# The inverse DFT along H as two row tiles of even and odd frequencies

## What was changed

The rows of the inverse along H are ordered by frequency, the 64 even ones before the 64 odd ones. For h and its mirror 64 - h the cosines of the even frequencies agree and those of the odd ones differ in sign (the sines the other way round), so each half needs only 64 output columns: one matmul of 64 rows for the even half and one for the odd half, in different row tiles and different PSUM banks. Eight channels make a step, with two banks each and four such pairs in turn. ScalarE copies the odd half to SBUF; VectorE adds and subtracts the halves into `V`, and GpSimd does the sine part of every second step, for which ScalarE copies the even sines too. The inverse along W waits for the cosines before its first product and for the sines before its second. As the frequencies are reordered, the edge update's mirrored addition is split in two.

```diff
@@ -28,7 +28,7 @@
 HM_1, HM_2 = slice(0, CB), slice(CB, 2 * CB)
 PAR_COLS, HPAR_COLS = 9, 5
 
-CONST_SHAPES = [("dft_w", P), ("dft_h", P), ("idft_h", P), ("idft_w_sum", P), ("idft_w_diff", P), ("identity", P),
+CONST_SHAPES = [("dft_w", P), ("dft_h", P), ("idft_h", HALF), ("idft_w_sum", P), ("idft_w_diff", P), ("identity", P),
                 ("edge_a", CB), ("edge_lower", CB), ("edge_upper", CB), ("sign", W_COLS), ("hartley_gain", 2 * CB),
                 ("par_mul0", PAR_COLS), ("par_add0", PAR_COLS), ("par_mul", PAR_COLS), ("par_add", PAR_COLS),
                 ("hpar_mul", HPAR_COLS), ("hpar_add", HPAR_COLS), ("gain0", 2), ("mirror", 2)]
@@ -53,7 +53,21 @@
 N_STEP = (NLAYER + 1) * N_G
 N_TILE = 3 * N_COMPLEX + 2 * N_G
 N_B = 3 * N_G
-N_C = CB // 4
+
+C_CH = 8
+N_C = CB // C_CH
+POOL_C = [j for j in range(1, N_C - 1, 2)]
+
+
+def c_sine_engine(j):
+    return 1 if j in POOL_C else 0
+
+
+def c_sines(j, e):
+    return sum(c_sine_engine(i) == e for i in range(j + 1))
+
+
+HF = np.array(list(range(0, H, 2)) + list(range(1, H, 2)))
 POS = np.array([0, HALF] + list(range(1, HALF)))
 RING = 8
 MLP_BANKS = 5
@@ -164,8 +178,11 @@
     c_h = cos(np.outer(k65, n))
     c_h[[0, 64]] *= 0.5
     s_h = sin(np.outer(k63, n))
-    m["dft_h"] = np.vstack([c_h, s_h])
-    m["idft_h"] = np.hstack([cos(np.outer(n, k65)), sin(np.outer(n, k63))])
+
+    m["dft_h"] = np.vstack([c_h, s_h])[:, HF]
+    even, odds = HF[:HALF], HF[HALF:]
+    m["idft_h"] = np.vstack([np.hstack([cos(np.outer(even, n[0:33])), sin(np.outer(even, n[1:32]))]),
+                             np.hstack([cos(np.outer(odds, n[0:32])), sin(np.outer(odds, n[1:33]))])])
 
     edge = cos(np.outer(POS[:2], n))
     c_w, s_w = 2 * cos(np.outer(k63, n)), 2 * sin(np.outer(k63, n))
@@ -227,6 +244,10 @@
 
         O1t = sb("O1", [P, 2 * 3 * 4 * P])
         O1 = [O1t[:, i * 12 * P:(i + 1) * 12 * P].rearrange("p (t n) -> p t n", n=4 * P) for i in range(2)]
+
+        odd_h = [O1t[:, i * C_CH * HALF:(i + 1) * C_CH * HALF].rearrange("p (h c) -> p h c", c=C_CH) for i in range(4)]
+        even_s = [O1t[:, (4 * HALF + 31 * i) * C_CH:(4 * HALF + 31 * (i + 1)) * C_CH].rearrange("p (h c) -> p h c", c=C_CH)
+                  for i in range(2)]
         ring_own = sb("ring_own", [P, 4 * 8 * CB])
         rows_out = [t[:, 8 * i * CB:8 * (i + 1) * CB].rearrange("p (h c) -> p h c", c=CB)
                     for t in (O1t, ring_own) for i in range(4)]
@@ -265,7 +286,8 @@
         upper_added = sem("upper_added")
         edge_step, edge_done = sem("edge_step"), sem("edge_done")
         t_done, t_taken = sem("t_done"), [sem("t_taken_act"), sem("t_taken_dve")]
-        c_done, c_taken = sem("c_done"), [sem("c_taken_act"), sem("c_taken_dve")]
+        c_done, c_kept = sem("c_done"), sem("c_kept")
+        c_cosines_joined, c_sines_joined = sem("c_cosines_joined"), [sem("c_sines_joined_dve"), sem("c_sines_joined_pool")]
         d_done, odd_ready, rows_ready = sem("d_done"), sem("odd_ready"), sem("rows_ready")
         stored = [sem(f"stored{r}") for r in range(RING)]
 
@@ -285,7 +307,8 @@
             return bank[:, 6 if q == T_EDGE else T_BANKS[t_place(q) % len(T_BANKS)], :]
 
         def c_bank(j):
-            return bank[:, (6, 7, 3, 4)[j % 4], :]
+
+            return [bank[:, b, :].rearrange("p (c h) -> p h c", h=HALF) for b in ((6, 7), (3, 4), (5, 0), (1, 2))[j % 4]]
 
         def d_banks(k):
             return [bank[:, 2 * (k % 3) + t, :] for t in range(2)]
@@ -309,10 +332,6 @@
             p, n = GROUPS[g]
             o = (St[:, p * P:(p + n) * P], St[:, (p + n) * P:min(p + 2 * n, KW) * P], part_b(g))[i]
             copy(o, b_bank(j)[:, 0:o.shape[1]]).then_inc(b_taken[e], 1)
-
-        def take_c(copy, j, e):
-            copy(V[:, :, 4 * j:4 * j + 4],
-                 c_bank(j).rearrange("p (c h) -> p h c", h=P)).then_inc(c_taken[e], 1)
 
         def take_turn(copy, q, e):
             g, t = T_TILES[q]
@@ -336,6 +355,11 @@
                     copy(ZT[HALF:P, P - CB:CB, im + n - 1], part[HALF:P, :, 1, 0])
                     last = copy(ZT[:, P - CB:CB, im + n:im + 2 * n - 1], part[:, :, 1, 1:n])
             last.then_inc(t_taken[e], 1)
+
+        def join_sines(eng, v, even, odds):
+            q = HALF // 2
+            eng.tensor_tensor(v[:, HALF + 1:HALF + q, :], even, odds[:, q:HALF - 1, :], ALU.add)
+            return eng.tensor_tensor(v[:, HALF + q + 1:, :][:, ::-1, :], odds[:, q:HALF - 1, :], even, ALU.subtract)
 
         def fold(eng, k, u, shared=False):
             if shared or k == LOAD_OF.index(LOAD_OF[k]):
@@ -486,6 +510,9 @@
                     for i in range(AHEAD, N_G):
                         take_difference(u, i)
                     pool.wait_ge(mlp_taken, u * N_TILE + N_TILE)
+                    for i, j in enumerate(POOL_C):
+                        pool.wait_ge(c_kept, u * N_C + (j + 1))
+                        join_sines(pool, V[:, :, C_CH * j:C_CH * (j + 1)], even_s[i % 2], odd_h[j % 4]).then_inc(c_sines_joined[1], 1)
 
         @block.tensor
         def _(pe):
@@ -707,29 +734,38 @@
                     last.then_inc(t_done, 1)
                 for j in range(N_C):
 
-                    needed = {0: T_EDGE, 1: T_EDGE + 2, 2: T_EDGE + 3, 3: T_EDGE + 4, (P - CB) // 4: N_TT - 1}.get(j)
+                    needed = {0: T_EDGE + 2, 1: T_EDGE + 4, 2: T_EDGE + 6, 3: N_TT - 1}.get(j)
                     if needed is not None:
                         for e in range(2):
                             pe.wait_ge(t_taken[e], u * t_copies(N_TT - 1, e) + t_copies(needed, e))
-                    if j >= 4:
-                        pe.wait_ge(c_taken[j % 2], u * (N_C // 2) + ((j - 4) // 2 + 1))
-                    for i in range(4):
-                        last = mm(c_bank(j)[:, i * P:(i + 1) * P], ZT[:, 4 * j + i, :], mat["idft_h"],
-                                  start=True, stop=True)
+                    else:
+                        pe.wait_ge(c_cosines_joined, u * N_C + (j - 3))
+                        e = c_sine_engine(j - 4)
+                        pe.wait_ge(c_sines_joined[e], u * c_sines(N_C - 1, e) + c_sines(j - 4, e))
+                    pe.nop(nofuse=True)
+                    for i in range(C_CH):
+                        for r in range(2):
+                            last = mm(c_bank(j)[r][:, :, i], ZT[r * HALF:(r + 1) * HALF, C_CH * j + i, :],
+                                      mat["idft_h"][r * HALF:(r + 1) * HALF], start=True, stop=True)
                     last.then_inc(c_done, 1)
-                for e in range(2):
-                    pe.wait_ge(c_taken[e], (u + 1) * (N_C // 2))
+                pe.wait_ge(c_cosines_joined, (u + 1) * N_C)
                 for k in range(NCHUNK):
                     if k >= 3:
                         pe.wait_ge(rows_ready, u * NCHUNK + (k - 2 + DRAINED))
                     even, odds = d_banks(k)
                     h0, n = 4 * k, min(4, NSUM - 4 * k)
                     s = 1 if n == 1 or k == 0 else 0
+                    if k == 0:
+
+                        mm(even[:, 0:n * CB], mat["idft_w_sum"], V[:, 0:n, :], start=True, stop=True)
+                        for e in range(2):
+                            pe.wait_ge(c_sines_joined[e], (u + 1) * c_sines(N_C - 1, e))
                     if n > s:
-                        mm(odds[:, s * CB:n * CB], mat["idft_w_diff"], V[:, HALF + h0 + s:HALF + h0 + n, :],
-                           start=True, stop=True)
-                    mm(even[:, 0:n * CB], mat["idft_w_sum"], V[:, h0:h0 + n, :], start=True,
-                       stop=True).then_inc(d_done, 1)
+                        last = mm(odds[:, s * CB:n * CB], mat["idft_w_diff"], V[:, HALF + h0 + s:HALF + h0 + n, :],
+                                  start=True, stop=True)
+                    if k:
+                        last = mm(even[:, 0:n * CB], mat["idft_w_sum"], V[:, h0:h0 + n, :], start=True, stop=True)
+                    last.then_inc(d_done, 1)
 
             pe.wait_ge(const_loaded, 16)
             pe.wait_ge(zeros_set, 2)
@@ -794,9 +830,14 @@
                         if t_engine(q) == 0:
                             act.wait_ge(t_done, u * N_TT + (q + 1))
                             take_turn(copy, q, 0)
-                    for j in range(0, N_C, 2):
+                    for j in range(N_C):
                         act.wait_ge(c_done, u * N_C + (j + 1))
-                        take_c(copy, j, 0)
+                        (even, odds), v, q = c_bank(j), V[:, :, C_CH * j:C_CH * (j + 1)], HALF // 2
+                        copy(v[:, q, :], even[:, q, :])
+                        copy(v[:, HALF + q, :], odds[:, HALF - 1, :])
+                        if j in POOL_C:
+                            copy(even_s[POOL_C.index(j) % 2], even[:, q + 1:, :])
+                        copy(odd_h[j % 4], odds).then_inc(c_kept, 1)
                     for k in range(NCHUNK - 1):
                         act.wait_ge(d_done, u * NCHUNK + (k + 1))
                         if k >= 2:
```

(17 more changed lines are left out.)

## The computation

```python
for w1, b1, w2, b2 in layers_0_to_2:          # complex weights, as pairs
    xs = rfft2(x, axes=(1, 2))
    o1r = relu(xr @ w1[0] - xi @ w1[1] + b1[0])
    o1i = relu(xi @ w1[0] + xr @ w1[1] + b1[1])
    o2r = o1r @ w2[0] - o1i @ w2[1] + b2[0]
    o2i = o1i @ w2[0] + o1r @ w2[1] + b2[1]
    x = irfft2(softshrink(o2r, 0.01) + 1j * softshrink(o2i, 0.01)) + x
f = fft2(x); Xh = (f.real - f.imag)[:, :, :W // 2 + 1]
o2 = relu(Xh @ w1 + b1) @ w2 + b2
x = ifft2(softshrink(o2, 0.01)).real + x
```

## Baseline

| what | value |
|---|---|
| time, median of 3 (lowest to highest) | 5298.26 us (5298.1 to 5298.46) |
| the profiled execution: its time, its span | 5297.84 us, 5295.9 us |
| busy: TensorE matmul, TensorE load, VectorE, ScalarE, GpSimd | 97%, 60%, 61%, 35%, 52% |
| granted clock of TensorE | 0.999 |
| chain that ended last: TensorE, of it line 717 | 96%, 6% |
| line 717: matmul passes, load passes | 3072, 3072 |
| ScalarE's copy of one bank, 128x512, to `V` | 0.60 us |
| VectorE's copy of one bank, 128x512, to `V` | 0.69 us |

### Its profile

One profiled execution on the slowest core, in us unless ns is written; L12 is line 12 of the kernel. 1 busy time (PEld: TensorE's weight loads), 2 busy tenths in 40 slices (PEclk: granted clock), 3 DMA queues, 4 the chain that ended last, 5 costly groups with the idle time before them and its releaser, 6 DMA issues.

```text
span 5295.9 us, 123771 instructions
## 1 busy us (share of the span) xinstructions
PE 5137.3 (97%) x45296; PEld 3199.9 (60%) x45296; DVE 3227.0 (61%) x5565; ACT 1877.8 (35%) x3570; POOL 2749.1 (52%) x2166
## 2 busy tenths in 40 slices
PE   6999999999999999999999999999999999999999
PEld 4565565755657466575665756657566575664755
DVE  5575655656566565665655656566565655656556
ACT  2242332424325243242432424324243342433424
POOL 3826628265381753817438174481744717347183
PEclk9999999999999999999999999999999999999999
DMA  4022140221402214022140321403123130231403
GB/s 109 14 70 53 26 103 14 70 53 26 106 11 70 53 26 106 12 74 48 32 100 13 75 45 35 97 15 87 31 49 83 23 93 17 62 70 26 102 5 73
DMA packets 599838, 288.18 MB, mean 54 GB/s; under 512 B 567920, under 2 KB 574576, under 8 KB 599280
## 3 DMA queue, kind: packets, MB, share of 16 engines
q1 hardware_dynamic: 599280, 280.38, 23.0%
HBM read 128.53 MB, written 100.66 MB: 43 GB/s over the span
## 4 chain that ended last, share of the span: by engine, by line
PE 96%; DVE 2%; issue 1%; ACT 1%; DMA 0%; SPq 0%; POOL 0%; DVEq 0%; ACTq 0%; POOLq 0%
PE bank L525 58%; PE bank L502 7%; PE bank L717 6%; PE bank L516 4%; PE bank L646 4%; PE bank L652 4%; PE bank L731 3%; PE bank L729 3%; PE bank L706 3%; PE bank L519 2%; DVE S L816 1%; DVE S L814 1%; ACT O L772 0%; DMA T<-x 0%; DVE S L314 0%
## 5 line engine op out<-in xcount | busy, mean ns | idle before, releaser
L525 PE MATMUL bank<-S,M 64*64 64x512 f32 (+2 forms) x15552 | 1820.3, 550 | 59.5 <-DVE S L816 29.2
L525 PE MATMUL bank<-O,M 64*64 64x512 f32 (+2 forms) x15552 | 1814.4, 550 | 1.6
L814 DVE SCALAR_TENSOR_TENSOR S<-bank,prm,S 128x512 f32<-128x512 f32 (+1 forms) x1152 | 852.0, 740 | 1321.9 <-PE bank L525 1321.9
L772 ACT ACTIVATE O<-bank,prm 128x512 f32<-128x512 f32 (+1 forms) x1296 | 791.2, 645 | 2282.4 <-PE bank L525 2257.9
L525 PEld LDWEIGHTS bank<-S,M 64*64 64x64 f32 x15552 | 849.3, 132 | 882.3 <-issue 771.2
L525 PEld LDWEIGHTS bank<-O,M 64*64 64x64 f32 x15552 | 854.7, 132 | 690.4 <-issue 577.1
L454 POOL TENSOR_SCALAR S<-S,prm 128x1024 f32<-128x1024 f32 (+2 forms) x432 | 1116.1, 2584 | 0.1
L816 DVE SCALAR_TENSOR_TENSOR S<-bank,prm,S 128x512 f32<-128x512 f32 (+1 forms) x1152 | 858.6, 745 | 40.6
L450 POOL TENSOR_TENSOR mark<-const 1x1 f32<-1x1 f32 x432 | 79.8, 185 | 1244.6 <-PE bank L525 1244.6
L457 POOL TENSOR_SCALAR S<-S,prm 128x512 f32<-128x512 f32 x384 | 596.1, 1552 | 0.0
L425 POOL TENSOR_TENSOR w_in<-w_in,const 128x768 f32<-128x768 f32 x16 | 23.5, 1466 | 1081.6 <-DMA par_in<-par 1081.6
(11 more groups left out here) (68 smaller groups left out, 4627.3 us busy)
## 6 DMA issues: line engine op xcount, KB each, us to landing
T<-x SPq DMA_DIRECT2D x68, 768.0 KB, 8.9
T<-x SPq DMA_DIRECT2D x34, 1536.0 KB, 14.1
out<-ring_own SPq DMA_DIRECT2D x256, 192.0 KB, 3.2
out<-O SPq DMA_DIRECT2D x240, 192.0 KB, 3.0
ring_own<-S SPq DMA_DIRECT2D x336, 128.0 KB, 2.4
w_in<-w SPq DMA_DIRECT2D x48, 384.0 KB, 2.9
ring_own<-S SPq DMA_DIRECT2D x48, 112.0 KB, 2.3
out<-O SPq DMA_DIRECT2D x16, 144.0 KB, 2.2
```

Of the source, the lines that this page charges most:

```text
L525: return mm(o[c * NB:(c + 1) * NB], m[r * NB:(r + 1) * NB, col:col + NB], v[r * NB:(r + 1) * NB], start=start, stop=stop)
L772: act.activation(O1[s % 2][0:rows, t, 0:n], mix_bank(t)[0:rows, 0:n], ACT.Relu, bias=bias).then_inc(o1_ready, 1)
L814: dve.scalar_tensor_tensor(v, y, q[0:rows, hi:hi + 1], v, ALU.max, ALU.add).then_inc(upper_added, 1)
```

## Expected

The prediction took TensorE to bound the inverse along H, paced by stationary loads. Per block, a 0.7 us gain against 1.4 us hand-over and 0.2 us edge update gave net +0.9 us, times 16 +14 us: 5312 us, range 5235 to 5345.

## On the chip

New time over old: 1.0063, so slower.

The kernel takes 5332.01 us (median of 4, 5330.6 to 5332.58) against 5298.36 us before on the same chip: ratio 1.0063, 95% interval 1.0048 to 1.0078. It is 33.7 us slower, 2.1 us for each of the 16 units.

What follows compares the result with a forecast made beforehand.

Steps and rivals of the forecast that it cites:

- The load sets the pace, so the stage hardly shrinks.: Inverse along H: loading 128 stationary columns, not streaming 64, paces each pass, so the stage falls only to 20.9 us.
- The loads of the two row tiles overlap.: Inverse along H: if both tiles' loads overlap, each of 12 steps takes 16 x 109 ns = 1.74 us.
- A gain of 0.7 us a unit from a pace of 109 ns.: Inverse along H: at 109 ns, as in eight edge-turn passes, the stage takes 20.9 us, saving 0.7 us per block.
- The hand-over grows by 1.4 us.: Between inverse along H and next stage: last copy, cosine joins and sine joins expose about 2.3 us, 1.4 us more.
- 0.2 us for the split edge update.: VectorE's edge update, split in two by the reordered frequencies, perhaps adds 0.2 us per block.
- TensorE's clock stays where it was.: Whole kernel: an unstated assumption that TensorE's clock does not change; the sum has no term for it.
- forecast of +14 us: Whole kernel: net +0.9 us per block, times 16, giving 5312 us; slower had chance 0.53.
- The way to the other side: Inverse along H: 64-row loads hide, stage about 15 us, 4.5 us per block saved, 5225 us; faster overall had 0.32.

## Review

### Why the prediction was right in direction and too small in size

The changed kernel takes 33.7 us more, 5332.01 us instead of 5298.36. The main cause: the change halves the columns that TensorE streams, and the stage it acts on, the inverse along H, is paced by loading the stationary operand, which the change leaves at 128 columns. The stage took 21.60 us before and 21.66 us after. So nothing paid for the longer hand-over behind the stage, where TensorE waits 0.74 us a unit more, nor for the lower clock that followed it, 14.85 us in all.

- *The load sets the pace, so the stage hardly shrinks.* This held, and it was the step that decided the sign. It was read from loads that last 192 ns for 128 columns, 137 ns for 64, and 132 ns for 64 with half the rows. These lengths alone could not carry it, as loads of the same 128 rows and 128 columns last 141 ns in the turns, where passes start 109 ns apart, nearly as far as here (112.5 ns). The runs confirmed it from both sides: streaming 128 columns instead of 64 in seven of eight passes left the stage at 21.66 us, and loading 64 columns instead of 128, with half of the results left out, brought it to 11.57 us. The Trainium skill, "TensorE: Matmul & The Clock Gate", section "LDWEIGHTS (loading the stationary operand)", states that a load's time goes by its columns and not by its rows; these runs agree: 128 columns took 112.5 ns a pass with 128 rows (21.60 us / 192) and 112.8 ns a pass in each tile with 64 rows (21.66 us / 192), and 64 columns with 64 rows took 60 ns.
- *The loads of the two row tiles overlap.* This held: passes start 56.4 ns apart, while one tile starts one every 112.8 ns, and the spacing stayed when nearly all passes streamed twice the columns. The Trainium skill, "TensorEngine Tiling (Array Packing)", section "Key Properties", says that different tiles can load and multiply in parallel, and the spacing agrees.
- *A gain of 0.7 us a unit from a pace of 109 ns.* This failed: the pace stayed at 112.8 ns and the gain at nothing (+0.06 us). The 109 ns came from eight passes with 96 streamed columns in the turns, but the turns' passes with 128 columns start 109 ns apart too. So the 3.5 ns lie between the two stages and not between 96 and 128 columns, and the stage's own 112.5 ns was the better figure.
- *The hand-over grows by 1.4 us.* The mechanism was right (the copy of the last step, then the joins, stand ahead of the next product), but the term was too large: TensorE's gap between the inverse along H and the inverse along W grew from 0.88 to 1.62 us, 0.74 more, and the wait for the sines added 0.10. ScalarE's two tiny copies took 0.24 us together and overlapped with the large copy (the large one was counted on top of about 0.4 us of tiny ones), and the sine joins ran beside the first product, where the prediction had them exposed.
- *0.2 us for the split edge update.* No run isolates it. VectorE's mirrored additions took 100.1 us in all where they took 59.2, 2.6 us a unit more, and nearly all of that is hidden from TensorE: what is left after the stage, the gap, the sines and the clock is 4.4 us, about 0.3 us a unit, and in it the turns' waits for VectorE, which the kernel before does not have, are 1.7 us in all.
- *TensorE's clock stays where it was.* The sum took this for granted, and it is the step that failed by most. In 9 of 16 units the inverse along W ran at 1.2 GHz near its start and took 1.5 to 1.7 us longer, 14.85 us in all. The kernel with 128 streamed columns in seven of eight passes of the stage, and nothing else changed, took 5317.16 us; the one with useless products in the gap 5319.63 us; the changed kernel 5332.01 us. In both of the former the inverse along W took 21.00 to 21.01 us in all units, and the kernel before, with its gap lengthened to 1.47 us, kept its clock as well: it took the gap and the 64-column stage together. So the forecast of +14 us was close to what the change costs at full clock (+18.5 us) and less than half of what it costs as it stands. That it came close to the former is partly luck: the gain of 0.7 us a unit that did not come and the hand-over that was counted 0.56 us too long (1.4 instead of 0.74 + 0.10) nearly cancelled. The Trainium skill, "TensorE: Matmul & The Clock Gate", section "What's actually happening", says that a gate sets the clock by how busy TensorE has recently been; the runs agree in that an idle gap of 1.62 us was followed by the lower clock only behind the stage with 64 streamed columns.
- *The way to the other side: the loads hide, and the stage falls to what ScalarE and VectorE need, 5225 us.* This did not come, as the stage stayed at 21.66 us. Its sum was also off: from 21.6 to 15 us with 1.4 and 0.2 us lost is 5.0 us a unit, not 4.5, so about 5218 us.

### What to carry to other kernels

Before splitting a matmul into row tiles, ask which of its two halves sets the pace: compare the spacing of its passes with that of passes that stream fewer columns, or with the load's length at other column counts. Where the load does, as here, fewer streamed columns gain nothing (21.60 to 21.66 us), while fewer stationary columns do (11.57 us with half of them). A change that thins out TensorE's streaming can also cost clock behind the next idle gap, here 14.85 us, so the granted clock of the stretch after the change belongs in the comparison, and not only the stage itself.

### What the runs showed of the hardware that was not expected

- The same gap led to the lower clock or not by what TensorE had streamed before it. With 64 streamed columns in each pass and a gap of 1.62 us, 9 of 16 units were hit, with 128 columns in seven of eight passes and the same gap none, and with 64 columns, half the stationary columns and gaps of 1.61 to 2.38 us, all 16. With full 128-row passes of 128 columns and a gap of 1.47 us it was none.
- More work made the kernel faster twice: streaming 128 columns instead of 64 in seven of eight passes of the stage saved 14.85 us, and 32 useless products in the gaps saved 12.4 us.
- A load of 64 rows and 64 columns took 135 ns and one of 64 rows and 128 columns 188 ns, a ratio of 1.4, but the stage took 21.66 us with the latter and 11.57 us with the former, a ratio of 1.9. The two lengths differ by 53 ns and the paces in a tile by 52.5 ns (112.8 and 60.3), so the record's length has a part that does not count towards the pace, and the columns do.
